# Rows B of a selective scan: spread over the partitions by DMA from DRAM instead of by TensorE

**Profiler page.** The page is one execution under the profiler, slowest core; times in us unless marked ns, Lnnn a source line. Parts: engine busy times, 40 slices in busy tenths (PEclk is TensorE's granted clock), DMA queues, the critical chain, the costliest instruction groups (busy, mean ns, idle before and its releaser), DMA issues. The chain is left out here.

```text
span 18947.8 us, 198453 instructions
## 1 busy us (share of the span) xinstructions
PE 14157.4 (75%) x62344; PEld 6221.9 (33%) x62344; DVE 10889.5 (57%) x12273; ACT 7466.1 (39%) x10330; POOL 3101.9 (16%) x2596
## 2 busy tenths in 40 slices
PE   5677777777777777777777777777778777777777
PEld 2323333233333333333333332333323333233232
DVE  6746566465665556655565554656546665465633
ACT  2234334443344433434344343443434334343434
POOL 2302122021221112211022120211202112021100
PEclk8778778787777778878787787887878778787778
DMA  1111211111111111110111111111111111111110
GB/s 41 53 23 33 46 35 43 27 30 44 35 45 30 36 33 35 46 35 32 30 35 50 33 33 29 35 47 35 42 22 33 46 36 45 22 33 45 33 35 14
DMA packets 376627, 679.12 MB, mean 36 GB/s; under 512 B 51168, under 2 KB 249824, under 8 KB 373040
## 3 DMA queue, kind: packets, MB, share of 16 engines
q1 hardware_dynamic: 375472, 664.92, 14.7%
HBM read 555.89 MB, written 106.17 MB: 35 GB/s over the span
## 5 line engine op out<-in xcount | busy, mean ns | idle before, releaser
L1162 DVE TENSOR_REDUCE max<-PS 128x2 f32<-128x768 f32 (+2 forms) x4608 | 4080.7, 920 | 5431.3 <-PE PS L731 4735.3
L943 ACT ACTIVATE big<-PS 128x768 f32<-128x768 f32 (+2 forms) x4608 | 3409.2, 782 | 5754.1 <-PE PS L757 4429.5
L731 PE MATMUL PS<-k_stack,big 96*128 96x384 bf16 (+2 forms) x9216 | 2845.5, 409 | 1745.8 <-ACT big L943 797.5
L757 PE MATMUL PS<-big,k_stack 99*128 99x384 bf16 (+2 forms) x9216 | 2533.0, 385 | 777.6 <-DVE max L1162 271.8
L1230 POOL TENSOR_TENSOR ring<-ring 128x768 f32<-128x768 f32 x1536 | 2799.8, 1823 | 1874.3 <-DVE ring L1084 1727.0
L577 PE MATMUL PS<-ring,W 128*128 128x384 f32 x6144 | 2838.2, 592 | 40.5 <-DVE ring L1073 38.7
L836 ACT ACTIVATE ring<-delta,a_neg 128x384 f32<-128x384 f32 x3072 | 1714.7, 608 | 2628.1 <-DVE ring L1084 2603.0
L1084 DVE TENSOR_TENSOR_SCAN ring<-ring,last 128x384 f32<-128x384 f32 x2048 | 2355.2, 1190 | 226.7 <-ACT ring L836 105.6
L775 PE MATMUL PS<-big,v_aug 128*32 128x384 f32 (+2 forms) x18432 | 2334.4, 588 | 0.0
L1225 POOL COPY last<-ring 128x2 f32<-128x2 f32 x1024 | 209.8, 205 | 12464.8 <-DVE ring L1084 12464.8
L731 PEld LDWEIGHTS PS<-k_stack,big 96*128 96x128 bf16 x9216 | 720.2, 108 | 3786.9 <-ACT big L943 1703.0
(11 more groups left out here) (173 smaller groups left out, 11232.1 us busy)
## 6 DMA issues: line engine op xcount, KB each, us to landing
ring<-c_dram SPq DMA_DIRECT2D x1536, 192.0 KB, 3.0
parts_dram<-parts SPq DMA_DIRECT2D x288, 288.0 KB, 2.1
k_stack<-parts_dram SPq DMA_DIRECT2D x576, 144.0 KB, 5.2
big<-parts_dram SPq DMA_DIRECT2D x576, 144.0 KB, 7.5
big<-params SPq DMA_DIRECT2D x16, 3084.0 KB, 11.6
h_dram<-ring SPq DMA_DIRECT2D x16, 576.0 KB, 2.9
hA<-h_dram SPq DMA_DIRECT2D x16, 576.0 KB, 3.7
outT<-xt SPq DMA_DIRECT2D x16, 576.0 KB, 3.2
```

Of the source, the lines that this page charges most:

```text
L731: x = mm(dst, q_stack[0:KQ, r, 2 * p + j, qb * P:(qb + 1) * P], k_stack[0:KQ, r, 2 * p + j, c * C3:c * C3 + cols], start=True, stop=not diag)
L757: x = mm(PS[:, base + j, s:C3], k_stack[0:KQ + 3, r, h, kb * P:(kb + 1) * P], q_stack[0:KQ + 3, r, h, qc * C3 + s:(qc + 1) * C3], start=Tr ...
L943: A(wts[:, n % 4, :, s:C3], PS[:, bank(step):bank(step) + 2, s:C3], ACT.Exp, scale=HD ** -0.5).then_inc(S[READ[step]], 1)
L1162: reduce(max3[:, qb, 2 * p:2 * p + 2, c], PS[:, b0:b0 + 2, 0:cols], AX.X, ALU.max).then_inc(S[READ[("max", q, i)]], 1)
```

**Timings so far.**

- time, median of 3 runs: 18927.37 us (18924.99 to 18934.77)
- the profiled execution: time 18949.56 us, span 18947.8 us, granted TensorE clock 0.776
- TensorE (PE) busy: 14157.4 us, 75%
- VectorE (DVE) busy: 10889.5 us, 57%
- ScalarE (ACT) busy: 7466.1 us, 39%
- GpSimd (POOL) busy: 3101.9 us, 16%
- DMA: 679.12 MB, mean 36 GB/s; rows C: 1536 transfers of 192.0 KB, median 3.0 us from issue to landing
- drive product L1073: x1536, mean 937 ns, 571.2 us idle before it, 543.9 us of them until L653
- preparing B: L1035 and L1040 on VectorE: x32 each, mean 1405 and 1406 ns
- 24 windows of 50 us from 9000 to 10200 us: POOL busy 204.71 us; 106.66 us of that in the six windows in which DVE is busy for over 40 us

**Task.**

```
for each of 2 layers:                       # D_INNER 256, D_STATE 16
    xin, z = split(h @ Wi)
    xs     = silu(causal_conv(xin))
    dt, B, C = split(xs @ Wx)               # B, C: 16 rows over the tokens
    delta  = softplus(dt @ Wdt + bdt)
    h_n[t] = exp(delta * A_n) * h_n[t-1] + (delta * xs) * B_n[t]    # n = 0..15
    y      = sum_n h_n * C_n + xs * Dskip
    h      = layernorm(h + (y * silu(z)) @ Wo)
```

**Change tried.** B is copied out of PSUM together with C and both are written to DRAM, chunk by chunk; each B row comes back by a broadcasting DMA into its own ring of four rows in SBUF, issued once the drive four steps earlier is done. The drive reads this ring. The split into three parts, its constants, and the spreading matmul go, and with them TensorE's wait for the drive and the drive's wait for TensorE.

```diff
# DMA queue (sync)
-                    elif what == "bc_rest":
+                    elif what == "bc_out":
                         l = step[1]
                         sp.wait_ge(S["m_read"], taken(em, ("dbc", l)))
-                        sp.dma_start(c_dram[:, :], bc_rest[NS:2 * NS, :]).then_inc(S["c_out"], 16)
+                        for i in range(2):
+                            sp.dma_start(bc_dram[i, :, :, :].rearrange("k n t -> n k t"), bc_rest[i * NS:(i + 1) * NS, :].rearrange("n (k t) -> n k t", k=CH)
+                                         ).then_inc(S["bc_out"], 16)
                     elif what == "first":
                         l = step[1]
                         sp.wait_ge(S["delta_ready"], at(em, "delta_ready", 2 * l + 2))
                         for r in range(RING):
-                            n = r % NS
-                            sp.dma_start(c_sb[:, r, :], c_dram[n:n + 1, 0:C3].broadcast_to([P, C3])).then_inc(S[f"c_in{r}"], 16)
+                            sp.dma_start(b_sb[:, r, :], bc_dram[0, 0, r:r + 1, :].broadcast_to([P, C3])).then_inc(S[f"b_in{r}"], 16)
+                            sp.dma_start(c_sb[:, r, :], bc_dram[1, 0, r:r + 1, :].broadcast_to([P, C3])).then_inc(S[f"c_in{r}"], 16)
                     elif what == "scan":
+                        l, r = step[1:]
+                        if r + RING < STEPS:
+                            k, n = (r + RING) // NS, (r + RING) % NS
+                            sp.wait_ge(S["input_ready"], at(em, "input_ready", STEPS * l + r + 1))
+                            sp.dma_start(b_sb[:, r % RING, :], bc_dram[0, k, n:n + 1, :].broadcast_to([P, C3])).then_inc(S[f"b_in{r % RING}"], 16)
...
# TensorE
-                        pe.wait_ge(S["input_ready"], at(em, "input_ready", r1 + 1))
                         if r >= LAG:
+                            if r == LAG:
+                                pe.wait_ge(S["m_read"], taken(em, ("z", l, 1)))
                             pe.wait_ge(S["out_ready"], at(em, "out_ready", r1 - LAG + 1))
...
-                        if r + 1 < STEPS:
-                            k, n = (r + 1) // NS, (r + 1) % NS
-                            mm(PS[:, 2, 0:C3], pick[:, n, :], bc_parts[0:96, k * C3:(k + 1) * C3], start=True, stop=True).then_inc(S["b_bcast"], 1)
-                        if r >= LAG:
                             accumulate(l, r - LAG)
...
# ScalarE
-                        A(thirds(bc_hi[0:96, :]), slot()[0:96], ACT.Copy).then_inc(S["bc_hi"], 1)
-                    elif what == "bc_mid":
...
+                        A(thirds(bc_rest[0:2 * NS, :]), slot()[0:2 * NS], ACT.Copy).then_inc(S["m_read"], 1)
...
# VectorE
-                    elif what == "bc_rest":
...
-                    elif what == "bc_parts":
...
-                        dve.wait_ge(S["b_bcast"], at(em, "b_bcast", r1 + 1))
+                        dve.wait_ge(S[f"b_in{r % RING}"], at(em, f"b_in{r % RING}", 16 * (STEPS // RING * l + r // RING + 1)))
...
                         tt(state[:, r % RING, :, :], dx[:, :, k * C3:(k + 1) * C3],
-                           PS[:, 2, 0:C3].unsqueeze(1).broadcast_to([P, U, C3]), ALU.mult).then_inc(S["input_ready"], 1)
+                           b_sb[:, r % RING, :].unsqueeze(1).broadcast_to([P, U, C3]), ALU.mult).then_inc(S["input_ready"], 1)
```

More of the change, by code:

```diff
@@ L46 @@
     ("m_b1", 4), ("m_b2", 1), ("centre", P), ("mean_col", 1), ("identf", P), ("half_ident", P), ("sum_row", 4),
-    ("masks", 2), ("eps", 1),
+    ("eps", 1),
     ("wi_x", L * 256), ("wo_turned", L * U * D), ("conv_w", L * TAPS * 256), ("pe", IMG), ("expert", EXP * 2 * AW), ("m_w1", 4 * D), ("m_w2", 4 * D),
@@ L56 @@
 KEPT_COLS = F32_AT["wi_x"][0]
-BF_COLS = 3 * P + NS * P
+BF_COLS = 3 * P
 def mamba_order():
@@ L70, in mamba_order @@
             order.append(("affine", l))
-        order += [("conv", l, 0), ("silu_x", l, 0), ("conv", l, 1), ("silu_x", l, 1), ("dbc", l), ("dt_rows", l), ("bc_rest", l),
-                  ("bc_mid", l), ("bc_parts", l), ("dt", l, 0), ("abs", l, 0), ("dt", l, 1), ("abs", l, 1),
+        order += [("conv", l, 0), ("silu_x", l, 0), ("conv", l, 1), ("silu_x", l, 1), ("dbc", l), ("dt_rows", l), ("bc_out", l),
+                  ("dt", l, 0), ("abs", l, 0), ("dt", l, 1), ("abs", l, 1),
                   ("log", l), ("small", l, 0), ("z", l, 0), ("delta", l, 0), ("silu_z", l, 0), ("small", l, 1), ("z", l, 1),
@@ L263 @@
     tokens_in=48, m_full=len(SLOT), m_read=len(SLOT), ln_dev=3, affined=2,
-    dt_rows=2, bc_hi=2, bc_mid=2, bc_parts=2, c_out=32, dt_abs=4, dt_exp=4, dt_log=2,
-    delta_ready=4, b_bcast=L * STEPS, input_ready=L * STEPS, decay_ready=L * STEPS, state_ready=L * STEPS,
+    dt_rows=2, bc_out=64, dt_abs=4, dt_exp=4, dt_log=2,
+    delta_ready=4, input_ready=L * STEPS, decay_ready=L * STEPS, state_ready=L * STEPS,
     last_saved=L * (STEPS - NS),
+    b_in0=L * STEPS // RING * 16, b_in1=L * STEPS // RING * 16, b_in2=L * STEPS // RING * 16, b_in3=L * STEPS // RING * 16,
     c_in0=L * STEPS // RING * 16, c_in1=L * STEPS // RING * 16, c_in2=L * STEPS // RING * 16, c_in3=L * STEPS // RING * 16,
@@ L307, in fusion_kernel @@
         dx = sb("dx", [P, U, T])
-        bc_parts = sb("bc_parts", [P, T], bf16)
+        b_sb = sb("b_sb", [P, RING, C3])
         ring = sb("ring", [P, 16 * C3])
@@ L320, in fusion_kernel @@
         m_t1, m_t2, bc_rest = (ring[:, i * T:(i + 1) * T] for i in (2, 3, 4))
-        bc_hi, bc_mid = m_t1[:, 0:T // 2].bitcast(bf16), m_t1[:, T // 2:T].bitcast(bf16)
         e_small = ring[:, 5 * T:5 * T + T // 4].bitcast(mybir.dt.uint8)
@@ L378, in blocks @@
             return ap[:, a * P:z * P]
-        c_dram = nc.dram_tensor("c_dram", (NS, T), f32, kind="Internal")
+        bc_dram = nc.dram_tensor("bc_dram", (2, CH, NS, C3), f32, kind="Internal")
         h_dram = nc.dram_tensor("h_dram", (P, T), f32, kind="Internal")
@@ L395, in fusion_kernel @@
         centre, mean_col, identf, half_ident = w("centre"), w("mean_col"), w("identf"), w("half_ident")
-        sum_row, masks = w("sum_row"), w("masks")
+        sum_row = w("sum_row")
         ident, mask_q, mask_k = CB[:, 0:P], CB[:, P:2 * P], CB[:, 2 * P:3 * P]
-        pick = CB[0:96, 3 * P:].rearrange("p (n m) -> p n m", n=NS)
         m_w1 = m_w[:, 0:4 * P]
@@ L477, in program @@
                         for r in range(RING):
-                            n = r % NS
-                            sp.dma_start(c_sb[:, r, :], c_dram[n:n + 1, 0:C3].broadcast_to([P, C3])).then_inc(S[f"c_in{r}"], 16)
+                            sp.dma_start(b_sb[:, r, :], bc_dram[0, 0, r:r + 1, :].broadcast_to([P, C3])).then_inc(S[f"b_in{r}"], 16)
+                            sp.dma_start(c_sb[:, r, :], bc_dram[1, 0, r:r + 1, :].broadcast_to([P, C3])).then_inc(S[f"c_in{r}"], 16)
                     elif what == "scan":
-                        l, r = step[1] , step[2]
+                        l, r = step[1:]
[3 more added lines that the diff above has]
+                            sp.dma_start(b_sb[:, r % RING, :], bc_dram[0, k, n:n + 1, :].broadcast_to([P, C3])).then_inc(S[f"b_in{r % RING}"], 16)
                         if r >= 1 and r + RING - 1 < STEPS:
@@ L485, in program @@
                             sp.wait_ge(S["out_ready"], at(em, "out_ready", STEPS * l + r))
-                            sp.dma_start(c_sb[:, new % RING, :], c_dram[n:n + 1, k * C3:(k + 1) * C3].broadcast_to([P, C3])
+                            sp.dma_start(c_sb[:, new % RING, :], bc_dram[1, k, n:n + 1, :].broadcast_to([P, C3])
                                          ).then_inc(S[f"c_in{new % RING}"], 16)
@@ L637, in program @@
                         dense([(wdt[96:96 + RANK, l, u * P:(u + 1) * P], bc_rest[96:96 + RANK, :])]).then_inc(S["m_full"], 1)
[L638 to L642, removed]
                     elif what == "scan":
@@ L867, in program @@
                         A(thirds(bc_rest[96:96 + RANK, :]), slot()[96:96 + RANK], ACT.Copy).then_inc(S["dt_rows"], 1)
-                        A(thirds(bc_hi[0:96, :]), slot()[0:96], ACT.Copy).then_inc(S["bc_hi"], 1)
-                    elif what == "bc_mid":
-                        l = step[1]
-                        act.wait_ge(S["m_read"], taken(em, ("dbc", l)))
-                        A(bc_mid[0:96, :], bc_rest[0:96, :], ACT.Copy).then_inc(S["bc_mid"], 1)
+                        A(thirds(bc_rest[0:2 * NS, :]), slot()[0:2 * NS], ACT.Copy).then_inc(S["m_read"], 1)
                     elif what == "abs":
@@ L1031, in program @@
                         tt(thirds(dst), thirds(cen), slot(), ALU.mult).then_inc(S["m_read"], 1)
-                    elif what == "bc_rest":
[L1033 to L1036, removed]
-                    elif what == "bc_parts":
-                        l = step[1]
-                        dve.wait_ge(S["bc_mid"], at(em, "bc_mid", l + 1))
-                        stt(bc_parts[0:96, :], bc_mid[0:96, :], masks[0:96, 1:2], bc_rest[0:96, :], ALU.mult, ALU.add).then_inc(S["bc_parts"], 1)
```

(10 more changed lines are left out.)

**Forecast.** The prediction took VectorE to set the pace in about half the scan, where the drive from SBUF would exclude GpSimd. 18927 + 420 + 96 - 190 - 90 = 19163, so about 19170 us, range 18760 to 19500.

**Effect.** About level: a run takes 0.25% more time than it did.

The changed kernel takes 18979.34 us (median of 7 runs, 18958.48 to 18994.47) against 18934.77 us for the kernel before, a ratio of 1.0025 with a 95% interval of 1.0014 to 1.0037: 44.6 us slower. The profiled execution took 18983.21 us, its span is 18981.6 us, and the granted TensorE clock is 0.777 against 0.776.

The account below looks back on a forecast made before the run.

Parts of the forecast that it names:

- the forecast's direction: Whole kernel: predicted slower, with chances slower 0.64, same 0.08, faster 0.28.
- The exclusion (+420 us): Dense scan steps: drive reading B from SBUF cannot run beside GpSimd; 800 x 0.53 = +420 us.
- dense steps: Some 800 scan steps, about half of GpSimd's scan work, in stretches where VectorE itself sets the pace.
- TensorE's wait ("mostly no gain"): TensorE's 1138.1 us idle ahead of the spreading matmul: dropping it mostly gains nothing, since VectorE sets the pace there.
- the one 50 us window: Window cited for VectorE setting the pace: VectorE busy 48.42 us of 50, TensorE 37.80.
- The matmul (-190 us): TensorE's spreading of row B: gone in the other 740 steps, two thirds of 280 us on the path, -190 us.
- the forecast's rate: Gain expected from shortening the spreading matmul: 190 us for a matmul of 570 us.
- The first row of a layer (+96 us): Start of each of 32 layer passes: the drive waits about 3 us for its first row, +96 us.
- the dropped preparation (-90 us): Two VectorE products preparing B fall away in each layer pass: 32 x 2.8 = -90 us.

**Why the direction was right and the size was not.**

**The main cause.** The kernel became 44.6 us slower because the drive product (VectorE's multiplication of dx by row B of a scan step) now reads both operands from SBUF and so excludes GpSimd. With the operand put back into PSUM alone, all transfers kept, the changed kernel took 18701.35 us: this one place costs 278.0 us. Two gains paid most of it back. With TensorE's wait for the drive put back alone the changed kernel took 19145.97 us, so dropping that wait is worth 166.6 us; with the old order of the steps put back alone, by two empty steps in each layer, it took 19134.04 us, so the moved order is worth 154.7 us. The three do not add up (278.0 - 166.6 - 154.7 = -43.3, not +44.6): each was measured with the others in place, and the remaining 88 us are not assigned to any single part. So the forecast's direction owes something to luck: these three prices alone would add up to a faster kernel.

**The exclusion (+420 us): right in kind, somewhat large.** The forecast took from the trace before that a GpSimd copy stretched from 0.19 to 1.13 us beside a VectorE product of two SBUF operands, and added 0.53 us to each of some 800 dense steps. In the scan of the first layer, where nothing else runs, the 47 steps from the first drive to the last took 201.55 us instead of 181.93 (119.85 to 321.40 and 119.80 to 301.73 us), which is 0.42 us a step. Beside attention it was less: with the operand put back into PSUM alone, a loop turn, which holds 96 steps, is 15.6 us shorter (1142.4 against 1158.0 us), where the forecast's 420 us make 26 us for each of the sixteen elements. Overall the operand in SBUF cost 278.0 us when undone in the changed kernel, and 378.9 us when done alone in the kernel before, where TensorE still waits for the drive. The Trainium skill states this rule in "SBUF — State Buffer", section "Who interferes with whom": a VectorE instruction with two SBUF inputs "contends with a GpSimd instruction that reads SBUF", and one with at most one such input, outside the two-port performance modes, does not. The trace agrees: GpSimd's copy of the last column takes 0.73 us beside the drive from SBUF and 0.19 us beside the drive from PSUM.

**TensorE's wait ("mostly no gain"): wrong.** This is the step that failed. The forecast argued that the 1138.1 us in which TensorE idled for the drive lay where VectorE sets the pace, so that dropping them bought nothing. Dropping the wait bought 166.6 us. TensorE now waits for GpSimd's product of two steps earlier, which is ready sooner: it idles 1128.4 us ahead of its sums, against 1599.8 us with the drive's wait put back. The forecast's reason holds in the scan at the start: a step takes 4.29 us there with the wait and without it. But only about 270 of the 1138.1 us lay ahead of the first attention weights. About 870 us lay in two stretches of the loop turn, from the end of the fourth set of attention weights to the end of the fifth and from the end of the sixth to the next first set, and over these VectorE was busy for 64% and 75% of the time, not for the 97% of the one 50 us window that the forecast went by. Putting the wait back made each of the two stretches 5.4 us longer per turn.

**The matmul (-190 us): wrong.** In the kernel before, cutting it from 384 columns to 8 made it 300 us shorter in all and changed the time by -15.5 us, not told apart from nothing; at the forecast's rate it would have been about -100 us. The forecast counted the instruction's own time as time on the path. TensorE did not even become 300 us less busy, but only 65.5 us less: above all, the sums that follow the matmul took 167.2 us longer. What dropping the instruction altogether is worth was not measured alone.

**The moved order (not in the forecast): 154.7 us.** Steps that leave the list shift all steps that are woven by weight. An element's second and third set of attention weights together take 296 to 297 us in every kernel with the new order and 310 to 312 us in every kernel with the old one, whichever way B comes. In the old order TensorE stood up to 5.4 us in front of a maximum that waited behind five preparing instructions on VectorE, in the stretch shown; how much of the gain such waits make up is not shown. The order alone, in the kernel before, brought 58.3 us; the gain of one stretch is partly lost in others.

**The first row of a layer (+96 us) and the dropped preparation (-90 us): about even in the sum, not measured alone.** The first drive of the program waits 3.57 us for its row, yet starts at 119.85 us against 119.80: VectorE was ready for it about as much earlier, which fits the two dropped products of 1.4 us each. All waits of the drive for rows make 61.2 us.

Together: the forecast let 516 us of cost (420 + 96) be paid back by 280 (190 + 90), which left 236 us. Measured, a cost of 278.0 us was paid back down to 44.6 us, mostly by two gains: the dropped wait, which the forecast had put at nothing, and the moved order, which it had not seen.

**What to carry to other kernels.**

Before moving a VectorE operand out of PSUM, look at what GpSimd does in the same microseconds: with the operand in PSUM this kernel was 278.0 us faster, while making the spreading matmul 300 us shorter was worth 15.5 us, not told apart from nothing. One window with a full engine does not price a wait: see over which stretches the wait lies, and price it with an experiment that puts back nothing but the wait. Where a program weaves its steps by weights, dropping a step is two changes; keep the old places with empty steps to see the one without the other.

**What the runs showed of the hardware.**

Twice as many broadcast rows, 982.36 MB moved in all instead of 679.12, left a row's landing at 3.1 us against 3.0, and the kernel with all of it and the operand in PSUM was 1.25% faster than the one before. The same page and section of the Trainium skill say that transfers do not contend with a compute engine; the drive from PSUM kept its length under this traffic, 932 ns on average against 937 ns, which agrees.

The exclusion stretches both sides and moves a cost to where the next instruction stands: in the changed kernel the delayed copy lets GpSimd's product start 0.09 us after the scan pair instead of 0.44 us before it with the operand in PSUM (154.00 after 153.91, 154.44 before 154.88 us), and the product grew from 1.80 to 2.46 us, the scan pair from 3.03 to 3.37 us. Only the drive's operand had changed; scan and product read what they read before.
